# The last batch's expert stage: five places for sorted tokens, two weight loads between the scatters, the residual add behind the normalization

## What was changed

Four edits, all for the last batch of the last layer:

1. Groups 3 and 4 of sorted tokens get places of their own, in PB (attention probabilities, not in use any more), through the new helper `tokens`. The semaphores `xloaded` and `ystored` become five of each. All five xloads are issued at once behind the scatters; none waits for a store of this batch. Transposes, copies and stores use `tokens(k)`.
2. The loads of weights 0 and 1 are issued between the scatters: load 0 behind the second indirect DMA of eight, load 1 behind the sixth.
3. The residual add waits for the second half of the normalization.
4. "collect" waits for five `ystored` semaphores, where there were three (for other batches the two new ones ask for nothing).

```diff
@@ dispatch
             P.do("scatter", M, b, i, total=P.count(("scatter", b), 32), after=t)
+            if (M, b) == (1, B - 1) and i % 2 == 0:
+                load_weights(M, b, i // 2, mo["tile"], t)
+
+    def load_weights(M, b, j, first, t):
+
+        k = j if (M, b) == (1, B - 1) and j >= WXN else (first + j) % WXN
+        return P.do("wload", M, b, j, slot=k, total=P.count(("wload", k), 16), after=t)
@@ experts
-                k = (first // GROUP + q) % XS
+                k = (first // GROUP + q) % XS if q < XS or not last else q
...
-                here["w", j] = P.do("wload", M, b, j, slot=k, total=P.count(("wload", k), 16), after=t)
+                here["w", j] = P.end["wload", M, b, j] if last and j < 2 else load_weights(M, b, j, first, t)
...
-                xload(j // GROUP + 2, t)
+                if not last:
+                    xload(j // GROUP + 2, t)
...
-        xload(0, P.end["scatter", M, b, 3])
-        xload(1, P.end["scatter", M, b, 3])
+        for q in range(EGROUPS if last else 2):
+            xload(q, P.end["scatter", M, b, 3])
@@ build
+        def tokens(k):
+
+            return XSB[:, k, :] if k < XS else PB[:, k - XS, 0:128 * GROUP]
@@ gpsimd, collect
-                    for k in range(XS):
+                    for k in range(EGROUPS):
                         g.wait_ge(ystored[k], s.more["stored"][k])
@@ gpsimd, residual
+                    if b == B - 1:
+                        g.wait_ge(ln_done, ln_no["g1", b, 1])
                     e.tensor_tensor(xs, xs, zs, ALU.add).then_inc(residual, 1)
@@ sync, xload
-                    if s.n > XS:
+                    if s.n > XS and k < XS:
                         g.wait_ge(ystored[k], ystores[s.n - 1 - XS].more["total"])
```

More of the change, by code:

```diff
@@ L357, in wload @@
             if j < ETILES:
-                k = j if last and j >= WXN else (first + j) % WXN
                 t = here["down", j - WXN] if j >= WXN and not last else 0.0
-                here["w", j] = P.do("wload", M, b, j, slot=k, total=P.count(("wload", k), 16), after=t)
+                here["w", j] = P.end["wload", M, b, j] if last and j < 2 else load_weights(M, b, j, first, t)
         def up(j):
@@ L424, in collect @@
         for i in range(4):
-            t1 = P.do("collect", M, b, i, total=P.count(("collect", b), 32), stored=[P.total["ystore", k] for k in range(XS)],
+            t1 = P.do("collect", M, b, i, total=P.count(("collect", b), 32), stored=[P.total.get(("ystore", k), 0) for k in range(EGROUPS)],
                       after=t)
@@ L749, in build @@
         collected = [sem("collected%d" % b) for b in range(B)]
-        ystored = [sem("ystored%d" % k) for k in range(XS)]
-        xloaded = [sem("xloaded%d" % k) for k in range(XS)]
+        ystored = [sem("ystored%d" % k) for k in range(EGROUPS)]
+        xloaded = [sem("xloaded%d" % k) for k in range(EGROUPS)]
         wloaded = [sem("wloaded%d" % k) for k in range(ETILES)]
@@ L1140, in tensor @@
                     for j in range(GROUP):
-                        p = e.transpose(bank[k][:, 128 * j:128 * j + 128], XSB[:, x["slot"], 128 * j:128 * j + 128], identf[:, :])
+                        p = e.transpose(bank[k][:, 128 * j:128 * j + 128], tokens(x["slot"])[:, 128 * j:128 * j + 128], identf[:, :])
                     p.then_inc(bank_full[k], 1)
@@ L1548, in vector @@
                     x, w = step_of["xload", M, b, j // GROUP].more["slot"], step_of["wload", M, b, j]
-                    o = XSB[:, x, 128 * (j % GROUP):128 * (j % GROUP) + 128]
+                    o = tokens(x)[:, 128 * (j % GROUP):128 * (j % GROUP) + 128]
                     g.wait_ge(bank_full[k], n)
@@ L1755, in sync @@
                     g.wait_ge(scattered[b], 128 * (M + 1))
-                    if s.n > XS:
+                    if s.n > XS and k < XS:
                         g.wait_ge(ystored[k], ystores[s.n - 1 - XS].more["total"])
-                    e.dma_start(XSB[:, k, :].rearrange("p (j d) -> p j d", d=128),
+                    e.dma_start(tokens(k).rearrange("p (j d) -> p j d", d=128),
                                 XSD[b][r:r + 128 * GROUP, :].rearrange("(j p) d -> p j d", p=128)).then_inc(xloaded[k], 16)
@@ L1765, in sync @@
                     e.dma_start(YSD[b][r:r + 128 * GROUP, :].rearrange("(j p) d -> p j d", p=128),
-                                XSB[:, k, :].rearrange("p (j d) -> p j d", d=128)).then_inc(ystored[k], 16)
+                                tokens(k).rearrange("p (j d) -> p j d", d=128)).then_inc(ystored[k], 16)
                 elif kind == "fetch":
```

## The computation

```python
x = x + _msa(_layernorm(x, ln1_w, ln1_b), w_qkv, w_proj)
x = x + _moe_mlp(_layernorm(x, ln2_w, ln2_b), gate_w, gate_b, w1, w2)

def _moe_mlp(x, gate_w, gate_b, w1, w2):            # E = 8 experts, hidden width 512
    logits = xf @ gate_w + gate_b
    one_hot = jax.nn.one_hot(jnp.argmax(logits, axis=-1), E, dtype=xf.dtype)
    h = jax.nn.gelu(jnp.einsum('td,edh->teh', xf, w1), approximate=True)
    y = jnp.einsum('teh,ehd->ted', h, w2)
    return jnp.einsum('te,ted->td', one_hot, y)
```

## Baseline

| what | value |
|---|---|
| median of 3 runs | 2727.24 us (2724.52 to 2735.22) |
| the profiled execution's own time | 2731.05 us |
| its span, first to last instruction | 2729.3 us |
| mean granted TensorE clock | 0.951 of 2.4 GHz |
| busy: PE, DVE, ACT, POOL | 86%, 68%, 65%, 34% |
| weight loads L1705, whole program | 108, 0.959 us each on POOL |

### Profiler output for the unedited kernel

One profiled execution on the slowest core, in us unless ns is written; L12 is line 12 of the kernel. 1 busy time (PEld: TensorE's weight loads), 2 busy tenths in 40 slices (PEclk: granted clock), 3 DMA queues, 4 the chain that ended last, 5 costly groups with the idle time before them and its releaser, 6 DMA issues. The chain is left out here.

```text
span 2729.3 us, 44206 instructions
## 1 busy us (share of the span) xinstructions
PE 2339.8 (86%) x15879; PEld 910.2 (33%) x15958; DVE 1854.0 (68%) x3041; ACT 1774.7 (65%) x3759; POOL 937.9 (34%) x1573
## 2 busy tenths in 40 slices
PE   5889989888888999888889989988989989989935
PEld 3222223222322344444444444322224323323315
DVE  6779997878787575454555655687986786786410
ACT  4278877767766655545556556578877777777711
POOL 5450142453264266337415124032022223222222
PEclk7699999999999999999999999999999999999967
DMA  4241113122214312431421222112114213312214
GB/s 161 94 126 27 33 32 111 42 65 85 81 27 136 112 52 76 136 93 40 125 78 63 59 63 68 41 37 70 26 29 138 63 31 113 91 31 82 90 38 148
DMA packets 137946, 205.59 MB, mean 75 GB/s; under 512 B 21136, under 2 KB 104464, under 8 KB 137552
## 3 DMA queue, kind: packets, MB, share of 16 engines
q1 hardware_dynamic: 119328, 141.64, 17.7%
q0 software_dynamic: 17536, 59.58, 7.1%
q10 hardware_dynamic: 864, 1.53, 0.2%
HBM read 138.60 MB, written 60.56 MB: 73 GB/s over the span
## 5 line engine op out<-in xcount | busy, mean ns | idle before, releaser
L1252 ACT ACTIVATE PB<-bank 128x512 f32<-128x512 f32 (+3 forms) x2944 | 1439.4, 557 | 578.8 <-PE bank L958 292.9
L1432 DVE TENSOR_REDUCE small<-unit 128x1 f32<-128x1024 f32 x1024 | 1210.2, 1218 | 242.8 <-PE unit L978 233.1
L978 PE MATMUL unit<-RK 61*128 61x512 bf16 (+4 forms) x2764 | 870.5, 375 | 134.3 <-DVE small L1432 74.8
L1098 PE MATMUL bank<-PB,VP 128*32 128x512 f32 (+3 forms) x5888 | 760.8, 570 | 13.5 <-ACT PB L1252 7.9
L958 PE MATMUL bank<-RK 64*128 64x512 bf16 x2048 | 676.5, 386 | 73.3 <-ACT PB L1252 40.1
L1429 DVE CUSTOM_DVE_ANT_0 unit<-unit,maskb 128x640 f32<-128x640 f32 (+7 forms) x512 | 387.6, 770 | 326.8 <-PE unit L978 306.8
L978 PEld LDWEIGHTS unit<-RK 61*128 61x128 bf16 (+1 forms) x2816 | 211.7, 95 | 568.8 <-issue 250.1
L958 PEld LDWEIGHTS bank<-RK 64*128 64x128 bf16 x2048 | 154.4, 94 | 503.5 <-ACT PB L1252 326.6
L1667 POOL CAST small<-small 128x8 bf16<-128x8 f32 x192 | 36.4, 190 | 745.7 <-DVE small L1432 538.5
L954 PE MATMUL bank<-RK 128*128 128x512 bf16 (+2 forms) x959 | 278.4, 299 | 2.4 <-ACT PB L1252 0.9
L953 PE MATMUL bank<-RK 128*128 128x256 bf16 (+3 forms) x934 | 268.5, 298 | 12.7 <-ACT PB L1252 4.5
(11 more groups left out here) (183 smaller groups left out, 2046.4 us busy)
## 6 DMA issues: line engine op xcount, KB each, us to landing
RK<-qk_parts SPq DMA_DIRECT2D x128, 192.0 KB
qk_parts<-SC SPq DMA_DIRECT2D x48, 384.0 KB, 2.6
RK<-rqk_parts SPq DMA_DIRECT2D x48, 384.0 KB
qk_parts<-SC SPq DMA_DIRECT2D x48, 256.0 KB, 3.1
RK<-qk_parts SPq DMA_DIRECT2D x128, 96.0 KB
XSB<-x_sorted SPq DMA_DIRECT2D x40, 192.0 KB, 4.2
y_sorted<-XSB SPq DMA_DIRECT2D x40, 192.0 KB, 2.2
qk_parts<-SC SPq DMA_DIRECT2D x48, 128.0 KB, 2.9
```

The source lines that it names most:

```text
L978: p = e.matmul(unit[k // 2 - 2][:, c0:c1], slot(L, u, 0, 0, rows)[:, 128 * qt:128 * qt + 128], slot(L, u, 1, 0, rows)[:, c0:c1], start=Tru ...
L1098: p = e.matmul(bank[k][32 * j:32 * j + 32, c0:512], VP[:, 8 * (pr // 8) + kt, 9 * h:9 * h + 32], prob(L, t)[:, c0:512], start=(kt == 0), s ...
L1252: e.activation(prob(L, t)[:, c0:512], bank[k][:, c0:512], ACT.Exp, scale=LAYERS[L].scale).then_inc(bank_free[k], 1)
L1432: e.tensor_reduce(m, unit[k // 2 - 2][:, :], AX.X, ALU.max, negate=True).then_inc(bank_free[k], 1)
```

## On the chip

New time over old: 0.9949, so faster.

| | before | changed |
|---|---|---|
| median | 2727.24 us (2721.45 to 2735.22, 7 runs) | 2711.34 us (2709.80 to 2716.47, 7 runs) |
| profiled execution, span | 2731.05, 2729.3 us | 2709.80, 2708.0 us |
| mean granted clock | 0.951 | 0.958 |

The ratio is 0.9949, 95% interval 0.9932 to 0.9967. The changed kernel measured a second time, beside other runs of before, gave 2715.54 us and 0.9965 (0.9952 to 0.9978).

What follows compares the result with a forecast made beforehand. In the last batch, steps waiting for one another, with PE's three token-load waits lowering its clock, were taken as the bound. Terms -2.13 + 2.54 + 0.30 - 14.63 = -13.92 us from 2727.24 gave 2713.3, range 2708.5 to 2721.

Steps and rivals of the forecast that it cites:

- Five loads at once: Last batch, first "up" to last "down": no later group waits for tokens, 31.25 us in place of 45.88, saving 14.63.
- the term that was called open: First group on PE: if the clock is up as the first "up" begins, 5.68 us and not 8.84, 3.2 less.
- The normalization: VectorE's eight instructions take 2.13 us in place of 4.26 once the add waits, so the chain starts 2.13 earlier.
- The loads between the scatters: Two weight loads on GpSimd ahead of the last scatter add 2 x 1.27 = 2.54 us to the chain.
- What the two early loads bring is nothing: Weights 0, issued at 2656.66 before the change, land by 2662.76 at the earliest; the first "up" started at 2663.08.
- The 10.3 us: Time allowed for weights 2 to land, from issue at 2657.07 to the third "up" at about 2667.4.
- at most 7.5: Landing time in us of weight loads 3 to 14; the last is there by 2679.5, wanted at about 2691.
- The bound of 6.1 us: Earliest landing of weights 0 after issue at 2656.66 before the change, so at 2662.76.
- The first token load: Behind the last scatter, with four loads behind it, takes 4.0 us in place of 3.70, so 0.30 more.
- the rest: Copies, stores and two more GpSimd waits at "collect", for stores long done, were costed at nothing.
- Rivals 1 and 3: Behind weights stand the later tokens (2720.1 us, chance 0.10), or even the first token load (2731.1 us, chance 0.05).
- Rival 2: Last scatter lands only with weight load 1, token loads start 0 to 1.8 us later, up to 2715.1; chance 0.10.

Runs made afterwards that it cites:

- e3: Changed kernel with two token loads at once and the other three behind the stores, three places, as before the change: 2725.33 us, ratio to before 1.0002.
- e10: The changed kernel itself measured a second time, beside other runs of before: 2715.54 us, ratio to before 0.9965.
- e1: Changed kernel with the residual add no longer waiting for the normalization, so it starts beside it again: 2714.05 us, ratio to before 0.9959.
- e2: Changed kernel with no weight load between the scatters, all weight loads behind the eight scatters: 2710.69 us, ratio to before 0.9949.
- e8: Changed kernel without early weight loads, token loads 2 to 4 held until weights 0 land, late waits first, unread matmuls in TensorE's gaps: 2708.61 us.
- e7: Changed kernel without early weight loads, and token loads 2 to 4 issued only when weights 0 have landed: 2711.88 us, ratio to before 0.9950.
- e4: Changed kernel with three places and three token loads at once, groups 3 and 4 loaded behind stores of groups 0 and 1: 2716.26 us, ratio 0.9966.
- e9: Changed kernel keeping its early loads, with late waits first and unread matmuls in TensorE's gaps: 2706.87 us, ratio to before 0.9934.

## Afterwards

### Why the prediction was right

The forecast of 2713.3 us lies between the two measurements of the changed kernel, 2711.34 and 2715.54, and both lie in the range. It gave 0.46 to faster by over 0.5% and 0.52 to within, and the two measurements lie on either side of that line. That the forecast lies between two medians 4 us apart is in part luck, as the first term shows.

- **Five loads at once** was the term that decides, -14.63 forecast. e3 takes this edit alone back and loses all of the gain; from the first "up" to the last "down" the two first profiles have -16.12. The 1.5 us more are the term that was called open: the clock rose within the first "up" (4.26 us) and not behind it, so that the three transposes took 0.33 and not 0.64. But the 45.88 us of before, from which the term was worked out, come from one profile with two sets behind waits at the lower clock. e3 has 41.32 for the same stretch, the changed kernel 29.76 and, in e10, 30.05: by these profiles the edit is worth 11.3 to 11.6 us, and by the medians 14.0 or 9.8. The mechanism is shown; the size of the term depends on how far the clock falls in the waits of before.
- **The normalization**, -2.13 forecast; 4.26 became 2.14, and e1 gives it back.
- **The loads between the scatters**, +2.54 forecast; +2.62 measured. The sentence "What the two early loads bring is nothing" was nearly right, but not for its reason: without them PE waits 0.38 us (e2) or 0.6 us (e8) for weights. It asked only whether weights 0 come ahead of the first "up". The weights that decide are weights 2, and five token loads side by side push their landing from 6.3 us to 8.3. The 10.3 us that the prediction allowed them held with two loads gone ahead of the last scatter; without that they are issued 2.54 us later against the tokens, and 7.8 are left. The sum stands, since the early loads were part of it. The last loads took 9.2 us and not "at most 7.5"; they were wanted much later.
- **The bound of 6.1 us** for weights 0 was not what it seemed: the trace links no landing to that load, and rows 5 tell of the others. In e7 SyncE's wait for it ended 4.3 us behind its issue (2658.36 to 2662.68).
- **The first token load**, 4.0 forecast, took 3.72; **the rest**, costed at nothing, took 0.46 more. The wait at "collect" makes 0.51, 0.77 for 0.26 us, and the fetches behind it took a little less; the prediction had asked whether the stores are done, and not what a wait costs in its place of the list.
- **Rivals 1 and 3** (tokens behind the weights) did not come. From 2657 to 2659 SP's queue got the larger part of the packets, and no group waited. But from 2664 to 2668, with group 0's store issued at 2665.12, only the weights' queue moved; that store took 8.5 us. The queues' packets in these two stretches (queue, packets, MB, share):

```profile
q1 hardware_dynamic: 780, 0.39, 66.1%
q0 software_dynamic: 87, 0.30, 39.7%
```

```profile
q0 software_dynamic: 451, 1.64, 102.8%
```

What is issued ahead of the backlog goes through beside it, and what is issued into it waits, as the earlier trace rows had it. But it doesn't wait until the weights are through. About 3.5 us behind its issue the store's packets begin, and then the two queues move alike; from 2670 to 2672:

```profile
q0 software_dynamic: 194, 0.71, 87.0%
q1 hardware_dynamic: 195, 0.10, 16.5%
```

The same is so before the change, behind the 6 packets of the earlier trace rows: from 2676 to 2678 the counts are 198 and 202. Much of the 9.25 us of group 2's load passes while the store of group 0, issued 0.4 us ahead of it on the same queue, takes 8.4; in e4 a load issued when that store had landed, and the weights were nearly through, takes 2.52. Why a queue moves nothing for the first 3.5 us is not shown. The Trainium skill ("DMA: Bandwidth & Descriptors", "Queues, rings and completion order") says that each DMA engine takes turns between its queues, packet by packet. The counts from 2670 to 2672 agree with that rule; those of the two earlier stretches don't, unless one queue had nothing ready there, which no run here shows.

- **Rival 2** (the last scatter held up by the load ahead of it) did not show: 2.22 us as before. Its rule was not tested, though. Load 1, issued at 2647.16, landed 3.9 us later, at 2651.06, ahead of the scatter at 2651.94, and could have held up nothing.

The gain in the tail from z is 15.3 us between the two first profiles (108.6 against 93.3), and the medians differ by 15.9 in one comparison and 9.4 in the other. e3, with the waits of before, has a tail of 104.4 us, 11.1 above the changed kernel's, so part of this spread is the clock's varying part of the tail before. How much of the rest is scatter ahead of z I can't tell from single profiles.

### What to carry to other kernels

Where small loads share the DMA engines with a long queue of large ones, issue the small ones early, so that none hangs on a store inside that queue, even if that takes a place of its own for each; three places brought most of it here, five the rest. They need not all go ahead of the queue: in e7 three went into it, and nobody waited. Ask of every wait what it does to TensorE's clock, and what comes late next when it is gone: here it was the third load of weights. In a tail that nothing overlaps, small things add up: the order of an engine's waits was worth 0.5 us at each of two places, and e9, with that and the clock kept up in the gaps, ends its last "down" some 5 us ahead of the changed kernel.

### What the runs showed of the hardware that was not expected

- A weight load's landing depends on what is in flight: 3.9 and 4.0 us for loads 1 and 2 of the changed kernel, with few others under way, 6.2 and 6.3 with two token loads beside (e7), 6.9 and 8.3 with five (e2), and 9.2 for the last loads of the changed kernel.
- The first set of 24 "up" matmuls, the same in every kernel, took 4.26, 4.39, 4.49, 4.54, 4.70, 4.77, 5.01 and, twice, 5.46 us in nine profiles: it starts at the lower clock, and the moment at which the granted clock goes to 1.00 moves by more than a microsecond from run to run. With TensorE kept busy ahead of it, it took 2.92.
- A semaphore that comes last costs GpSimd 0.26 us where it is the first of the waits ahead of an indirect DMA, and 0.77 where it is the last of five.
- A store that SyncE issues into a flow of weight loads moves no packet for about 3.5 us (issued at 2665.12 in the changed kernel, first packets at about 2668.6; in e4 2674.76 and about 2678.3). Then the two queues move about as many packets as each other, 194 and 195 in 2 us.
